# An adaLN block with a mixture of experts: the second round's shift transpose a turn later, lead and last chain re-placed, and 35 identity products on TensorE

**Trace summary.** The page is one execution under the profiler, slowest core; times in us unless marked ns, Lnnn a source line. Parts: engine busy times, 40 slices in busy tenths (PEclk is TensorE's granted clock), DMA queues, the critical chain, the costliest instruction groups (busy, mean ns, idle before and its releaser), DMA issues.

```text
span 471.0 us, 9850 instructions
## 1 busy us (share of the span) xinstructions
PE 427.7 (91%) x3598; PEld 168.2 (36%) x3598; DVE 393.9 (84%) x523; ACT 358.1 (76%) x552; POOL 155.9 (33%) x318
## 2 busy tenths in 40 slices
PE   2798699999999999999999999999999796979996
PEld 1443122222222222222222222222344554656663
DVE  4879499999999999999999999999765573767474
ACT  1552598989999899898998989899687663648682
POOL 5805867221323121412121212121153234615330
PEclk9986599999999999999999999999999897989999
DMA  6134003113122132230321312200000331326433
GB/s 152 27 45 65 2 6 38 22 25 37 17 32 27 21 37 38 27 53 9 38 40 25 38 17 31 34 12 5 5 5 8 108 122 49 123 64 181 122 132 97
DMA packets 26298, 22.77 MB, mean 48 GB/s; under 512 B 8788, under 2 KB 21114, under 8 KB 26250
## 3 DMA queue, kind: packets, MB, share of 16 engines
q1 hardware_dynamic: 23434, 21.12, 22.1%
q0 software_dynamic: 2528, 0.43, 0.6%
q10 hardware_dynamic: 288, 0.59, 0.5%
HBM read 13.33 MB, written 1.11 MB: 31 GB/s over the span
## 4 chain that ended last, share of the span: by engine, by line
DVE 51%; PE 35%; POOL 5%; issue 4%; ACT 2%; DMA 1%; SPq 0%; ACTq 0%; POOLq 0%
DVE tile_max L754 45%; PE ps L1071 6%; PE ps L1170 5%; PE ps L1146 4%; PE ps L1156 4%; PE ps L1057 4%; PE ps L1039 3%; PE ps L985 2%; DMA x_sb<-in_L_attn_qkv_dram 1%; PE ps L975 1%; DVE neg_max L761 1%; PE ps L1121 1%; PE ps L1113 1%; PE ps L1167 1%; DVE xn L747 1%
## 5 line engine op out<-in xcount | busy, mean ns | idle before, releaser
L754 DVE TENSOR_REDUCE tile_max<-ps 128x2 f32<-128x1024 f32 x256 | 295.9, 1216 | 13.5 <-PE ps L1039 13.5
L637 ACT ACTIVATE probs<-ps 128x1024 f32<-128x1024 f32 x341 | 264.9, 808 | 38.5 <-PE ps L1057 33.1
L1071 PE MATMUL ps<-probs,VS 128*9 128x256 f32 x2048 | 143.3, 383 | 0.0
L1057 PE MATMUL ps<-QS,KS 51*128 51x512 bf16 x512 | 135.8, 386 | 2.6 <-DVE bout_bc L853 1.1
L1039 PE MATMUL ps<-KS,QS 48*128 48x512 bf16 x512 | 121.4, 393 | 10.1 <-DVE tile_max L754 3.9
L1071 PEld LDWEIGHTS ps<-probs,VS 128*9 128x9 f32 x2048 | 39.5, 89 | 79.3 <-issue 51.2
L431 POOL DMA_DIRECT2D QS<-max_rows x64 | 35.6, 558 | 86.7 <-ACT max_rows L615 86.7
L1057 PEld LDWEIGHTS ps<-QS,KS 51*128 51x128 bf16 x512 | 33.8, 94 | 67.1 <-issue 34.5
L1039 PEld LDWEIGHTS ps<-KS,QS 48*128 48x128 bf16 x512 | 25.7, 93 | 75.9 <-DVE tile_max L754 46.1
L816 DVE TENSOR_TENSOR h_parts<-h1T,h_parts 128x512 fp32r<-128x512 f32 x32 | 25.5, 799 | 32.6 <-ACT h_parts L675 32.4
L421 POOL TENSOR_TENSOR max_parts<-neg_max,zeros 128x8 bf16<-128x8 f32 x32 | 6.3, 196 | 124.4 <-DVE neg_max L761 124.4
(11 more groups left out here) (125 smaller groups left out, 335.0 us busy)
## 6 DMA issues: line engine op xcount, KB each, us to landing
q_parts<-cw_rows_dram SPq DMA_DIRECT2D x16, 512.0 KB, 3.8
w<-in_L_ffn_w_dram SPq DMA_DIRECT2D x32, 64.0 KB, 2.3
attnT<-o_sb SPq DMA_DIRECT2D x126, 8.0 KB
KS<-k_parts SPq DMA_DIRECT2D x30, 48.0 KB
QS<-q_parts SPq DMA_DIRECT2D x30, 48.0 KB
x_sb<-in_L_attn_qkv_dram SPq DMA_DIRECT2D x4, 256.0 KB, 5.4
QS<-max_rows POOLq DMA_DIRECT2D x64, 3.0 KB, 2.0
w3s<-in_L_ffn_w_dram SPq DMA_DIRECT2D x16, 64.0 KB, 1.9
```

Source lines behind the costliest of these rows:

```text
L637: nc.scalar.activation(probs[:, first % NH:first % NH + wide, :], ps[:, bank:bank + wide, :], ACT.Exp, scale=SCALE).then_inc(probs_rdy, wide)
L754: nc.vector.tensor_reduce(tile_max[:, (i // KT) % 4, i % KT, :], ps[:, bank:bank + 2, :], AX.X, ALU.max).then_inc(tile_done, 1)
L1057: mm(ps[:, ST0 + h % 3, :], KS[r:r + ROWS, slot, kt * P:(kt + 1) * P], QS[r:r + ROWS, slot, half * HALF:(half + 1) * HALF], start=True, st ...
L1071: ins = mm(ps[c * 32:c * 32 + D + 1, AV, 0:QW], VS[:, 2 * n + a, kt, 0:D + 1], probs[:, (2 * i + a) % NH, q * QW:(q + 1) * QW], start=(kt ...
```

**Starting point.**

| what | before |
|---|---|
| median of 3 runs | 475.09 us (472.96 to 482.82) |
| the profiled execution's own time | 472.91 us |
| its span | 471.0 us |
| TensorE matmul busy | 427.7 us (91%) |
| VectorE busy | 393.9 us (84%) |
| ScalarE busy | 358.1 us (76%) |
| GpSimd busy | 155.9 us (33%) |
| mean granted TensorE clock | 0.963 |

**Reference program.**

```python
mod = (silu(c) @ wmod).reshape(2, 6, 1, 128)
sa, ca, ga, sb, cb, gb = (mod[:, k] for k in range(6))
ga = (2 * (ga >= 0) - 1) * maximum(abs(ga), 0.25)        # gb likewise
h = layernorm(x) * (1 + ca) + sa
q, k, v = split(h @ w_in + b_in, 3)                      # 16 heads
attn = softmax(einsum("bshd,bthd->bhst", q, k) / sqrt(8))
x = x + ga * (einsum("bhst,bthd->bshd", attn, v) @ w_out + b_out)
h = layernorm(x) * (1 + cb) + sb
probs = softmax(h @ gate_w.T + gate_b)
cw = top-2 of probs, zero elsewhere
for e in range(8):
    t = relu(h @ w1[e] + b1[e]); t = relu(t @ w2[e] + b2[e])
    out = out + cw[..., e:e+1] * (t @ w3[e] + b3[e])
x = x + gb * out
```

**Modification.** The second round's `max_transpose` and ScalarE's copy behind it go from turn 0 to turn 1. In the lead, TensorE's projections are dealt to other steps and the query and key projection of a group is cut into its two halves; VectorE does the statistics of the second group behind the silu; ScalarE follows. TensorE multiplies the identity with itself 20 times ahead of the modulation, 5 times behind it, and 10 times ahead of the first scores, into a PSUM bank that is written anew afterwards. In the visits, the reciprocals, layer norm and routing of groups 2 and 3 and the transposes of the routing weights are placed anew, and GpSimd does the reciprocal root of group 3 ahead of visit 4's last-layer weights.

```diff
--- before.py
+++ after.py
@@ -537,12 +537,14 @@
             last_rows()
             split_weights(3)
             rstd_of(GB, G)
-            weights(4)
+            split_weights(4)
+            rstd_of(GB + 1, G)
+            scale_last(4)
+            weights(5)
             split_rows(GB)
-            rstd_of(GB + 1, G)
-            weights(5)
+            weights(6)
             split_rows(GB + 1)
-            for v in range(6, VISITS):
+            for v in range(7, VISITS):
                 weights(v)
 
 
@@ -597,16 +599,15 @@
                 if n + 2 < 2 * GB:
                     upper_part((n + 2) // 2, n % 2)
             modulate(GB, 0, GATE, 0, 1)
+            v_by_heads(0)
             modulate(GB + 1, 0, AV, 0, 1)
             for j in range(2):
                 upper_part(GB, j)
-            v_by_heads(0)
+            v_by_heads(1)
             act.wait_ge(mod_mm, 3)
             nc.scalar.copy(g_raw[:, :, :, :], ps[:, AV, :].rearrange("p (m b e) -> p m b e", m=2, b=B)).then_inc(gates_raw, 1)
-            v_by_heads(1)
             for j in range(2):
                 upper_part(GB + 1, j)
-            v_by_heads(2)
 
             def rows_of_max(u):
                 act.wait_ge(maxT_mm, u + 1)
@@ -615,6 +616,7 @@
                 nc.scalar.copy(max_rows[:, u % 4, :], MAXT).then_inc(rows_rdy, 1)
 
             rows_of_max(0)
+            v_by_heads(G - 2)
             v_by_heads(G - 1)
 
             def output(u):
@@ -650,7 +652,7 @@
             for j in range(TURNS):
                 if 2 * j < CLUSTERS:
                     exponentials(6 * j, 2)
-                if j == 0:
+                if j == 1:
                     rows_of_max(1)
                 if j == TAIL + 4:
                     route_exponent(0)
@@ -692,24 +694,23 @@
 
             act.wait_ge(b12_in, 32)
             hidden1(0, 0)
+            gate_columns(0)
             hidden1(0, 1)
             for s in range(VISITS):
                 if s + 1 < VISITS:
                     hidden1(s + 1, 0)
                 hidden2(s, 0)
-                if s == 0:
-                    gate_columns(0)
-                if s == 2:
-                    modulate(GB, G, free_bank(GB), 3, 4)
+                if s == 5:
+                    route_exponent(1)
+                if s == 7:
+                    gate_columns(1)
                 if s + 1 < VISITS:
                     hidden1(s + 1, 1)
                 hidden2(s, 1)
+                if s == 2:
+                    modulate(GB, G, free_bank(GB), 3, 4)
                 if s == 3:
                     modulate(GB + 1, G, free_bank(GB + 1), 3, 4)
-                if s == 4:
-                    route_exponent(1)
-                if s == 6:
-                    gate_columns(1)
                 if s == NX + BEHIND:
                     sums_out(0)
                     sums_out(1)
@@ -775,9 +776,8 @@
                 nc.vector.tensor_tensor(parts[:, 2, cols(g)], qk_rest[:, 2 * g + j, :], parts[:, 1, cols(g)],
                                         ALU.subtract).then_inc(rdy, 1)
 
-            for g in range(GB):
-                dve.wait_ge(x_in[g], 16)
-                ln_stats(x_sb, g)
+            dve.wait_ge(x_in[0], 16)
+            ln_stats(x_sb, 0)
 
             dve.wait_ge(exp_c, 1)
             link(nc.vector.tensor_scalar(silu_tmp[:, 1, :], silu_tmp[:, 0, :], 1.0, None, ALU.add))
@@ -791,6 +791,8 @@
                 link(nc.vector.tensor_copy(modT[:, m, :], ps[:, bank, m.start * B:m.stop * B].rearrange("p (m b) -> p m b", b=B)))
                 nc.vector.tensor_scalar(modT1[:, m, :], modT[:, m, :], 1.0, None, ALU.add).then_inc(mod_rdy, 1)
 
+            dve.wait_ge(x_in[1], 16)
+            ln_stats(x_sb, 1)
             ln_norm(x_sb, 0, 0)
             modulation(slice(0, 2), 1, GATE)
             ln_norm(x_sb, 1, 0)
@@ -926,27 +928,26 @@
                 if s >= 1:
                     weigh(s - 1, 0)
                 if s == 0:
+                    reciprocals(GB + 1)
                     residual(GB)
                 if s == 1:
                     normalise(GB + 1)
                 if s == 2:
                     residual(GB + 1)
-                if s == 3:
-                    ln_norm(x2, GB + 1, G)
-                if s == 5:
-                    route_first(1)
+                if s == 6:
+                    route_second(1)
                 if s + 1 < VISITS:
                     split_h1(s + 1, 1)
+                if s == 1:
+                    ln_norm(x2, GB, G)
                 if s >= 1:
                     weigh(s - 1, 1)
-                if s == 0:
-                    reciprocals(GB + 1)
-                if s == 1:
-                    ln_norm(x2, GB, G)
+                if s == 2:
+                    ln_norm(x2, GB + 1, G)
                 if s == 4:
                     route_logits(1)
                 if s == 5:
-                    route_second(1)
+                    route_first(1)
                 if s == NX + BEHIND + 1:
                     add_back(0)
                     add_back(1)
@@ -958,14 +959,22 @@
         def _(pe):
             mm, tr = nc.tensor.matmul, nc.tensor.transpose
 
-            pe.wait_ge(silu_rdy, 1)
-            pe.wait_ge(wmod_in, 16)
+            def keep_busy(times):
+
+                for _ in range(times):
+                    mm(ps[:, AV, 0:P], ident[:, :], ident[:, :], start=True, stop=True)
+
             def modulation(parts, bank):
                 for m in parts:
                     ins = mm(ps[:, bank, m * B:(m + 1) * B], wmod_sb[:, m * E:(m + 1) * E], siluT[:, :], start=True, stop=True)
                 ins.then_inc(mod_mm, 1)
 
+            pe.wait_ge(consts, 1)
+            keep_busy(20)
+            pe.wait_ge(silu_rdy, 1)
+            pe.wait_ge(wmod_in, 16)
             modulation(range(2), GATE)
+            keep_busy(5)
 
             def xn_transposes(g, done, bank):
                 pe.wait_ge(xn_rdy, done + g + 1)
@@ -975,9 +984,10 @@
                     ins = tr(ps[:, bank, t * P:(t + 1) * P], xn[:, g % 2, t, :], ident[:, :])
                 ins.then_inc(xnT_mm, 1)
 
-            def project_qk(g):
+            def project_qk(g, *which):
                 pe.wait_ge(hT_rdy, g + 1)
-                for j, m in enumerate((q_mm, k_mm)):
+                for j in which:
+                    m = (q_mm, k_mm)[j]
                     if g == 2:
                         pe.wait_ge(rest_rdy, 2 + j + 1)
                     if g == 3:
@@ -1018,9 +1028,10 @@
             for g in range(GB):
                 xn_transposes(g, 0, g)
             for g in range(GB):
-                project_qk(g)
+                project_qk(g, 0, 1)
             modulation(range(2, 6), 1)
             xn_transposes(GB, 0, GATE)
+            keep_busy(10)
 
             def row_scores(i, first):
 
@@ -1080,26 +1091,29 @@
                 if i == 1:
                     pe.wait_ge(rest_rdy, 2)
                 row_scores(i, 0)
-                if i == 0:
+                if i < 2:
+                    project_v(2 * i)
+                    project_v(2 * i + 1)
+                if i == 2:
                     xn_transposes(GB + 1, 0, AV)
-                if i == 1:
-                    project_qk(GB)
-                if 2 <= i < 4:
-                    project_v(2 * i - 4)
-                    project_v(2 * i - 3)
-                if i == 4:
-                    gate_rows()
-                if 5 <= i < 7:
+                if i in (3, 4):
+                    project_qk(GB, i - 3)
+                if i in (5, 6):
                     project_v(2 * i - 6)
                     project_v(2 * i - 5)
                 if i == 7:
-                    project_qk(GB + 1)
-                if 8 <= i < 16:
-                    project_v(i)
+                    gate_rows()
+                if i in (8, 9):
+                    project_qk(GB + 1, i - 8)
+                if 10 <= i < 14:
+                    project_v(i - 2)
+                if 14 <= i < 16:
+                    project_v(2 * i - 16)
+                    project_v(2 * i - 15)
                 if i == KT + 4:
                     pe.wait_ge(gates_raw, 1)
                     max_transpose(0)
-                if i == 14:
+                if i == 13:
                     value_bias()
             pe.wait_ge(v_rdy, G)
             pe.wait_ge(stacks_set, 2)
@@ -1239,6 +1253,7 @@
 
             pe.wait_ge(probs_rdy, 2 * STEPS)
             pe.wait_ge(o_rdy, ROUNDS)
+            gate_transposes(0)
             spread_sums(GB)
             for s in range(VISITS + BEHIND):
                 for j in range(2):
@@ -1250,20 +1265,17 @@
                         last_layer(s - BEHIND, j)
                     if (s, j) == (0, 0):
                         project_out(GB)
-                    if (s, j) == (0, 1):
-                        gate_transposes(0)
                     if (s, j) == (1, 0):
                         spread_sums(GB + 1)
                     if (s, j) == (2, 0):
```

(5 more changed lines are left out.)

**After the run.** The kernel now needs 3.8% less time.

The changed kernel takes 457.48 us (median of 4 runs, 455.80 to 458.22) against 476.38 us (4 runs) of the kernel before. The ratio is 0.9621, with a 95% interval of 0.9552 to 0.969: faster by 3.8%. The profiled execution took 458.01 us, with a span of 456.2 us; that of the kernel before had 471.0 us, so the two traces differ by 14.8 us. Single executions of one kernel differ by over 10 us (30 timed ones of the kernel before in this study lie between 472.27 and 482.82 us). Much of that goes with TensorE's clock: of the 26 executions of the kernel before that were run beside the experiments, the four shortest (472.27 to 474.73 us) had a mean granted clock of 0.959 to 0.963, the other 22 (476.05 to 479.54 us) 0.947 to 0.957. Its trace, 472.91 us at 0.963, is one of the short kind, so a difference of two traces is read with care.

The account below looks back on a forecast made before the run. Past 57 us VectorE's maximum reductions were taken to bound the kernel, in the last 110 us TensorE. Gains of 4 + 2 + 1.5 + 7 + 2 = 16.5 us, less 1.5 for waits that only move, gave 460 us, range 452 to 468.

Parts of the forecast that it names:

- the last chain: Last 110 us, bound by TensorE: three waits of 11.1 us shrink by 7 us, and 2 us of clock come back.
- the front part: Start of the kernel and second round's transpose of the maxima: terms of 4, 2 and 1.5 us.
- GpSimd's order alone: TensorE's 4.79 us wait for group 3's normalised rows comes only from GpSimd's sequence of work and should almost vanish.
- Routing: In the last 110 us, TensorE's 4.18 us wait for routing weights loses perhaps half, as the work must fit VectorE's two steps.
- The wait for the reciprocals: In the last 110 us, TensorE's 2.14 us wait for reciprocals loses perhaps half.
- Shift transpose: Second round: a turn later, three tiles of scores are queued ahead and GpSimd is nearly done, so 4 us go.
- Lead: Start of the kernel: group 2's split projection hides, 2 us with smaller waits; first scores come about 1.5 us sooner.
- lie in idle places and cost nothing: Start of the kernel: the added identity products fill TensorE's idle places, at no cost in time.
- Idle time of VectorE in the lead reaches the end whole: Past 57 us VectorE's maximum reductions bound the kernel, so its idle time removed at the start shortens the total in full.
- The other side: Stalls reappear half a step later through late transfers, identity products don't raise the clock; only the first two terms hold: near 469 us.

**Why the prediction was right or wrong.**

Forecast were 460 us in a range of 452 to 468; measured were 457.48. The direction was right, and so was the reading that TensorE's stops in the last 110 us are worth most. The split was not: the last chain, forecast at 9 us, brought about 15, and the front part (lead and shift transpose), forecast at 7.5 us before the deduction of 1.5, brought 3.4 to 5.1. The two errors went against each other, so that the total came out as near as it did is partly luck.

**Main cause.** The kernel is faster because TensorE no longer stops and loses its clock in the last 110 us, the 16 expert visits. With the last chain's changes alone it took 462.56 us against 478.06: 15.5 us less, or 3.1%, where the whole change brings 3.8% (476.38 to 457.48 us). In the traces the stretch is 108.0 us long in the kernel before, 93.45 with the last chain's changes alone and 93.4 in the changed kernel: 9.0 us less idleness of TensorE and 5.6 us less work-time, as no work is done at half the clock any more. The rest is the front part's: without the last chain's changes it took 3.4 us off (478.06 to 474.63), on top of them 5.1 us (462.56 to 457.48, with ratios whose intervals overlap).

**Last chain: sized at 9 us, measured at 14.8 to 15.5.** The prediction read three waits, for the reciprocals (2.14 us), the normalised rows of group 3 (4.79) and the routing weights (4.18). It gave the last chain 7 of their 11.1 us and 2 us of clock; its own shares, nearly all of the second and half of the others, make almost 8 rather than 7. The traces show 10.7 of the 11.1 gone, against a new wait of 1.79 us. The most mis-sized term is the clock: each of the three stops was followed by 3 to 7 us at 0.50, which cost 1.7, 2.6 and 1.5 us of work-time, 5.8 in all. The prediction had read 4 us behind the second stop, at 1.5 us, and given the other two half a microsecond together.

**"GpSimd's order alone": wrong.** The prediction put the longest wait down to GpSimd, which computed the reciprocal root of group 3 behind other work. With that order alone put right TensorE still waited 2.17 us; VectorE held the rows as well, having them behind the next visit's split. Only with both the wait was gone, and the kernel at 0.981 of the kernel before for 0.993.

**Routing: right in kind, more than half.** It was said to lose perhaps half its wait. Dealt over two visits it lost 3.8 of 4.18 us; put back in one visit, the changed kernel's wait was 4.13 us again, with 1.7 us of low clock behind it, and it took 460.50 us. The wait for the reciprocals, of which half was expected to go, is gone whole; no run had their new place alone.

**Shift transpose: sized at 4 us, seen at 2.2 in two traces and at nothing in two others.** The second round's transpose of the maxima was to stop TensorE no longer once it stood a turn later, behind three tiles of scores. They did cover GpSimd: the wait fell from 3.51 to 0.35 us. What failed is that the next turn's scores stand behind the transpose, its copy on ScalarE and 16 products at the low clock: VectorE idled 3.33 us there, where it had idled 1.67 a turn after its first stop of 4.54. From the 18th reduction to the 25th the gain grew from 4.7 to 6.8 us in the changed kernel, and from 4.9 to 7.1 with the routing put back; there the clock was at 0.50 from 43 to 50 us. In the trace with all but the last chain's changes, and in that without the 35 products, it was at 0.50 from about 46 to 59 or 60 us, VectorE idled another 2.2 us, and the gain went from 1.8 to 1.7 and from 1.1 to 0.9 us. No run had this move alone.

**Lead: sized at 3.5 us, seen between 1.1 and 4.9.** In the changed kernel's trace the clock stayed up until 43 us and the 18th reduction ended 4.7 us earlier. The same lead, in the kernel with the last chain as before, had the clock at 0.50 from 21 us on; there the 18th ended at 45.47 us, 1.8 us earlier than in the kernel before. Re-ordering hid the projection whole only at the full clock: at the low one its half still left VectorE idle for 1.32 us.

**The 35 products of the identity: "lie in idle places and cost nothing".** The first 20 took 6.82 us and held the modulation until 8.18 us (it starts at 7.27 us without them). They brought the projections from 5.73 to 3.60 us and the first reduction forward by 0.7 us net. In the time they are worth nothing that can be measured: 457.14 us without them, 457.48 with them. The 1.5 us that the prediction gave to warmth and the earlier silu together were 1.2.

**"Idle time of VectorE in the lead reaches the end whole", less 1.5 us for waits that only move: wrong in part.** Between the 25th reduction and the end of attention 6.6 of the 6.8 us of the lead are lost again in the pair of traces. 2.0 are a wait that came with the new times (GpSimd held by a late load of weights near 202 us; it is also in the trace with the routing put back, whose lead was as fast, and in none of the slower leads). 5.1 us of work-time are a low clock in the last rounds, which the changed kernel doesn't own: it is also in the trace with the last chain changed alone, and absent from that without the products. The trace of the kernel before lacks it as well, and so is a short one of its kind. By the medians the front part did keep 3.4 to 5.1 us to the end. A forecast built on one trace can't see this term.

**The other side.** The warning was that the stalls come back half a step later. They did for 1.79 us, a wait for the weights that GpSimd splits. GpSimd's new order alone brought 0.88 us of it, and so did the changed kernel with the routing put back; the rest came with the routing dealt over two visits. GpSimd's split of group 3's rows then ran beside VectorE's routing and weighing, its two passes took 1.48 and 1.76 us for 1.04 and 1.27, and TensorE waited for the weights split behind them. One such overlap in the changed kernel:

```profile
395.34 1.76 POOL L497 TENSOR_TENSOR x_parts<-hT,x_parts 128x512 fp32r<-128x512 f32 x1
...
395.87 1.78 DVE L826 TENSOR_TENSOR h2T<-h2T,q_parts 128x512 f32<-128x512 f32 x1
```

The weighing takes 0.68 us where nothing of GpSimd's runs beside it. The Trainium skill ("SBUF — State Buffer", section "SBUF: two separate sides") says that GpSimd shares a port pair with VectorE as an exclusive lock: against a GpSimd instruction that reads SBUF, a VectorE instruction with two SBUF inputs either takes it first or waits for the whole of the other. The trace agrees in kind: the weighing, both of whose inputs stand in SBUF, ends 0.55 us behind GpSimd's pass.

**What to carry to other kernels.**

Price a stall of TensorE at its length and the low clock behind it: here three stops of 11.1 us together cost 5.8 us more. Before putting a wait down to one engine, ask when every other one on the chain could have been ready in program order; here the engine named held 2.6 of 4.8 us, and over half of that by slowing the other engine's instructions, not by its late result. And compare stage by stage, with what the clock did in each: a gain of 6.8 us in front was nil 300 us later in one pair of traces, while the medians of the partial changes gave it 3.4 to 5.1 us.

**What the runs showed of the hardware.**

The clock's falls are not a property of the code alone. Behind the last reductions TensorE has the same work in eight traces, with idle times of 0.39 and 0.6 us after a stretch of almost full activity; in five of them (among them that with the last chain's changes alone and that with all but them) the clock then fell to 0.50 for 6 to 7 us, with TensorE busy for 7.4 to 8.0 of the 8 us around it, and again 13 to 14 us after it had risen, 5.1 us of work-time lost, and in three (the kernel before, that with GpSimd's order alone, that without the products) it stayed at 1.00. In the lead it stayed up until 43 us in two of the three traces with the 35 products and fell at 21 us in the third; in the five without them it always fell between 20 and 23 us. What decides it is open.

In windows of 1 us the granted clock stood at 1.00 or 0.50 except where it changed. The Trainium skill ("TensorE: Matmul & The Clock Gate", section "What's actually happening") says that the gate knows two levels, 1.2 and 2.4 GHz, and that how many matmuls run before it opens varies from run to run with the same kernel. These traces agree with the two levels; what varies in them is where the clock falls, at 21 or at 43 us with the same lead.
